# GpSimd makes two of the three gated-value additions, and every engine's program is reordered

## The chip, the cores and the metric

The kernel runs on one core of a Trainium2 chip. The metric is device time in microseconds (us) for one launch, of which several runs were taken; the profile is one further execution. Engines are called as the profile does: PE (TensorE, with PEld for its weight loads), DVE (VectorE), ACT (ScalarE), POOL (GpSimd) and SP (SyncE, which here only issues DMAs).

## The reference

128 sequences of 64 tokens, 128 features each, pass through two transformer layers with residuals. All of it is float32.

- a: `x += softmax(q kT) v`, one head of width 128, with q from the layer norm of x and k, v from the context.
- b and z: `x += moe_attention(layernorm(x))`. 8 heads of width 64 and 5 experts. Each token and head picks 2 of 5 experts for its value and 2 of 5 for its output.
- c: 16-head cross attention on the context, with its own projections and a mask.
- d: a feed-forward part with activations rounded to 8 bits, a 3-tap convolution over the sequence, SiLU and a second rounding.

The change sits in b, in how the gated value is summed over the experts:

```
xv = einsum('btd,edk->btek', x, Wv)        # 5 expert values of width 64
wv = topk_mask(gl_v, 2) * sigmoid(gl_v)    # 8 heads x 5 gates
v  = einsum('bthe,btek->bhtk', wv, xv)     # sum over the 5 experts
```

## The kernel before

The 8192 tokens are cut into 64 tiles of 128 tokens (two sequences), and each tile goes through a, b, z, c and d. The kernel is a software pipeline written by hand: every engine has one list of (lag, part), and in step n it runs its parts in the order of the list, each on tile n minus its lag. So five or six tiles are in flight. `run` unrolls the first and the last steps and loops over the rest, two steps to a loop pass, since most small buffers come in pairs. The lag only says on which tile a part works; where it stands in time is set by its place in the list. No engine overtakes within its list: a part whose wait isn't over holds all that stands behind it.

Parts wait for each other with counting semaphores: `need(engine, event, count)` waits until the event has been signalled count times, `sig` signals it. `need(.., t + 1)` asks for the same tile's result, `need(.., t)` for the previous tile's (a buffer must be free).

The gated values go like this. `b_vgates` (POOL, L330) makes 8 x 5 gates, `b_vprod` (POOL, L339) multiplies them into `b_VP`, 128 x 2560. `b_vsum` (DVE) adds in three instructions: L996 adds experts 0 and 1 to 2 and 3 (128x1024), L998 adds the two halves (128x512), L1000 adds the fifth expert and writes `b_V` (128x512). `b_values` on PE reads `b_V`. The output side is `z_prod` (POOL, L358, into `z_P`) and `z_sum` (DVE, L986, L988, L990, into `z_Z`), which PE turns in `z_turn`; ACT copies it out (`z_t`), and `z_down` multiplies it.

Other parts that the steps touch:

- PE: all products have line L606 and all transposes L609, so the tiles tell them apart. `z_turn` writes bank b1, which also holds the transposed probabilities, so it waits for `b_pt` on ACT, which empties that bank (`need(pe, "b_P", t + 2)`), besides `z_Z`. `d_turng` turns `d_g2`, `c_turn` turns `c_xn` and `cin`, `c_proj` follows on `c_XT`, `a_scores` is `a_Q` times `a_K`.
- ACT: plain copies have line L381 (`b_pt`, `c_xt`, `b_os` and others). `c_masks` is L387, `b_tanh` L423, `c_qs` L446, `d_gt` L515, `a_norm`, `b_norm` and `c_norm` L542, `d_norm` L553, `d_scale` L560. The exponentials are three parts of eight instructions, `c_exps0`, `b_exp`, `c_exps1`.
- DVE: `b_maxes` L973, `bn_x` and its like L883, `a_end` L946, `z_end` L1012, `ln_vareps` L925, `ln_negmean` L930, `b_recips` L1006, `d_gabsmax` L1045, `d_gscale` L1084 (writes `d_g2`), `b_masks` L967.
- POOL: `ln_pow` L317 makes the three reciprocal deviations of a step between `ln_vareps` and `ln_negmean`; `a_bias` L324 waits for the previous tile's `a_end`.
- SP: load, load1, store in this order. The store waits for `d_end`, and the next loads stand behind it on the queue.

Of the kernel before, what the change touches and what calls it, by code (L numbers as in the profile page):

```python
# [8 lines left out]
ALU = mybir.AluOpType  # L9
# [9 lines left out]
H0, DH, E = 8, 64, 5  # L19
# [46 lines left out]
def moe_transformer(nc, x, ctx1024, mask, w, consts, out):  # L66
# [5 lines left out]
    with ExitStack() as ctx:  # L72
# [69 lines left out]
        b_VP = sb("b_VP", [P, H0, E, DH])  # L142
        b_V = sb("b_V", [P, H0, DH + 1])
        b_max, b_E, b_PT = sb("b_max", [P, 8]), sb("b_E", [P, 512]), sb("b_PT", [P, 512])
        b_O = sb("b_O", [P, H0, DH + 1])
# [3 lines left out]
        b_V1, b_V2 = sb("b_V1", [P, H0, 2, DH]), sb("b_V2", [P, H0, DH])  # L149
# [29 lines left out]
        def need(eng, name, count):  # L179

            if not isinstance(count, int):
                eng.wait_ge(ev[name], count)
            elif count > 0:
                eng.wait_ge(ev[name], min(count, TILES))
# [16 lines left out]
        def sig(ins, name):  # L201
            return ins.then_inc(ev[name], 1)
# [85 lines left out]
        @block.gpsimd  # L288
        def _(pool):

            fills = ((c_V[:, :, :, :], 0.0),
                     (z_Z[:, XV:ZW], 0.0), (m_wo[DH:P, 2, :], 0.0), (d_XP[:, :, :], 0.0),
                     (b_V[:, :, DH:DH + 1], 1.0), (ones[:, :], 1.0), (onesb[:, :], 1.0),
                     (neground[:, :], -ROUND), (posround[:, :], ROUND), (halfneg[:, :], -0.5),
                     *((c_V[64 * b:64 * b + 64, :, b, HD:VW], 1.0) for b in range(2)))
            for n, (ap, value) in enumerate(fills):
                nc.gpsimd.memset(ap, value).then_inc(zeroed, 1)
                pool.wait_ge(zeroed, n + 1)
            pool.wait_ge(w_in, 16 * len(weights))

            def late():
                pool.wait_ge(setup_v, SETUP_BIAS)


            def rstd(s):
                def part(t, i):

                    need(pool, s + "_var", t + 1)
                    sig(nc.gpsimd.tensor_tensor(stat[s][i][:, 9:10], stat[s][i][:, 8:9], halfneg[:, :], ALU.pow),
                        s + "_rstd")  # L310
                return part

            def ln_pow(t, i):

                need_batch(pool, "ln_var", t - LN_FROM + 1)
                need_each(pool, lambda s: ln_done[s], t, -1)
                sig(nc.gpsimd.tensor_tensor(ln_r[i][:, :], ln_v[:, :], halfneg[:, 0:1].broadcast_to([P, len(LN)]),  # L317
                                            ALU.pow), "ln_rstd")

            def a_bias(t, i):  # L320

                pool.wait_ge(x_in[i], tile_dmas(t, i))
                need(pool, "a_x1", t)
                sig(nc.gpsimd.tensor_tensor(a_xb[:, :], xin[i][:, :], a_bv[:, :], ALU.add), "a_xb")  # L324

            def b_vgates(t, i):
                need(pool, "b_mask", t + 1)
                need(pool, "b_sg", t + 1)
                need(pool, "b_VP", t)
                sig(nc.gpsimd.tensor_tensor(b_wv[:, :], b_sg[:, :], b_mask[:, 0:NG], ALU.mult), "b_wv")  # L330

            def b_vprod(t, i):

                need(pool, "b_wv", t + 1)
                need(pool, "b_GX", t + 1)
                need(pool, "b_V", t)
                g = b_wv[:, :].rearrange("p (h e) -> p h e", e=E).unsqueeze(3).broadcast_to([P, H0, E, DH])
                v = b_GX[:, 2 * NG:].rearrange("p (e k) -> p e k", e=E).unsqueeze(1).broadcast_to([P, H0, E, DH])
                sig(nc.gpsimd.tensor_tensor(b_VP[:, :, :, :], g, v, ALU.mult), "b_VP")  # L339

            def b_coef(t, i):

                need(pool, "b_recip", t + 1)
                need(pool, "b_mask", t + 1)
                need(pool, "z_ZP", t)
                sig(nc.gpsimd.tensor_tensor(b_cf[:, :].rearrange("p (h e) -> p h e", e=E),  # L346
                                            b_mask[:, NG:2 * NG].rearrange("p (h e) -> p h e", e=E),
                                            b_r[:, :].unsqueeze(2).broadcast_to([P, H0, E]), ALU.mult), "b_cf")

            def z_prod(t, i):  # L350

                need(pool, "b_cf", t + 1)
                need(pool, "b_OS0", t + 1)
                need(pool, "b_OS1", t + 1)
                need(pool, "z_Z", t)
                a = b_O[:, :, 0:DH].unsqueeze(1).broadcast_to([P, E, H0, DH])
                c = b_cf[:, :].rearrange("p (h e) -> p e h", e=E).unsqueeze(3).broadcast_to([P, E, H0, DH])
                sig(nc.gpsimd.tensor_tensor(z_P[:, :, :, :], a, c, ALU.mult), "z_ZP")  # L358

            def c_bias_add(t, i):  # L360
                need(pool, "z_x2", t + 1)
                need(pool, "c_x3", t)
                sig(nc.gpsimd.tensor_tensor(c_xb[:, :], x2[i][:, :], c_bias[:, :], ALU.add), "c_xb")  # L363

            rstd_x3 = rstd("x3")
            run(pool, [
                (3, b_vgates), (3, b_vprod), (1, a_bias), (5, c_bias_add), (2, ln_pow), (3, b_coef), (3, z_prod),
                (5, rstd_x3)], {2: late})

        @block.scalar  # L370
        def _(act):
# [185 lines left out]
            def d_scale(t, i):  # L557
# [5 lines left out]
            a_norm, b_norm = norm_of(0, xin, a_xn, "a_xn", "a_T"), norm_of(1, x1, b_xn, "b_xn", "b_T")  # L563
            c_norm, d_norm = norm_of(2, x2, c_xn, "c_xn", "c_T"), norm("x3", x3, d_xn, "d_xn", "d_q2")
            c_exps0, c_exps1, c_pt0, c_pt1 = c_exps(0, c0), c_exps(1, c1), c_pt(0, c0), c_pt(1, c1)
            run(act, [
                (5, d_scale), (2, b_ks), (1, a_exp), (5, d_xt), (4, c_exps0), (2, b_exp), (4, c_exps1), (2, b_pt),
                (1, a_pt), (4, c_pt0), (3, z_t), (3, c_masks), (4, c_pt1), (5, d_tanh), (2, b_os), (4, c_ot),
                (0, a_xt), (1, b_norm), (-1, a_norm), (3, c_norm), (1, b_xt), (3, c_xt), (0, a_qkvs), (1, b_gxs),
                (3, c_qs), (5, d_gt), (1, b_tanh), (3, c_vs), (1, b_qs), (1, b_sigmoid), (4, d_norm)])  # L570

        @block.tensor
        def _(pe):
# [218 lines left out]
            def c_down(t, i):  # L792
# [7 lines left out]

            c_turnp0, c_turnp1 = c_turnp(0, c0), c_turnp(1, c1)
            run(pe, [
                (3, c_turnp0), (1, b_turnp), (2, z_turn), (0, a_mix), (3, c_turnp1), (2, z_down), (3, c_values),
                (1, b_values), (3, c_turno), (-1, a_turn), (3, c_down), (0, b_turn), (-1, a_proj), (2, c_turn),
                (0, b_gatevals), (2, c_proj), (-1, a_scores), (4, d_turng), (0, b_queries), (0, b_keys),
                (4, d_down), (2, c_scores), (3, d_turn), (0, b_scores), (-1, a_turnp), (3, d_hidden)], {-1: late_sums, 0: late_taps, 1: late_rest, 2: late_end})

        @block.vector
        def _(dve):
            dve.wait_ge(w_first, 16 * len(first_weights))  # L810
            dve.wait_ge(zeroed, 12)
            v = nc.vector
# [179 lines left out]

            def b_vsum(t, i):
                need(dve, "b_VP", t + 1)
                need(dve, "b_O", t)
                sig(v.tensor_tensor(b_V1[:, :, :, :], b_VP[:, :, 0:2, :], b_VP[:, :, 2:4, :], ALU.add), "b_V1")  # L996
                need(dve, "b_V1", t + 1)
                sig(v.tensor_tensor(b_V2[:, :, :], b_V1[:, :, 0, :], b_V1[:, :, 1, :], ALU.add), "b_V2")  # L998
                need(dve, "b_V2", t + 1)
                sig(v.tensor_tensor(b_V[:, :, 0:DH], b_V2[:, :, :], b_VP[:, :, 4, :], ALU.add), "b_V")  # L1000

            def b_recips(t, i):
                need(dve, "b_OS0", t + 1)
# [82 lines left out]
            def d_end(t, i):  # L1086
# [9 lines left out]
            d_rsc = clipped(4, QCLIP, 0, "d_am", "d_rs", "d_q3")  # L1096
            d_rcp = inverse(3, 4, "d_rs", "d_sc", "d_q2")
            d_grsc = clipped(12, 2 * QCLIP, 8, "d_gam", "d_grs", "d_gq")
            d_grcp = inverse(11, 12, "d_grs", "d_gsc", "d_g2")
# [4 lines left out]
            aggr_x, aggr_x1, aggr_x2, aggr_x3 = aggr_to(0), aggr_to(1), aggr_to(2), aggr("x3")  # L1104
            vareps_x3 = vareps("x3")
            run(dve, [
                (2, b_maxes), (-1, bn_x), (3, z_sum), (2, b_vsum), (3, z_end), (1, a_end), (3, bn_x2), (1, bn_x1),
                (4, c_recips), (-1, aggr_x), (3, aggr_x2), (1, aggr_x1), (4, c_normalise), (1, ln_vareps),
                (5, d_silu), (2, b_recips), (1, ln_negmean), (5, d_gabsmax), (4, c_end), (4, bn_x3), (5, d_grsc),
                (4, aggr_x3), (4, vareps_x3), (5, d_grcp), (5, d_gcoef), (5, d_gscale), (1, b_compare),  # L1110
                (3, c_spread), (1, b_ranks), (4, nmr_x3), (1, b_masks), (4, d_absmax), (4, d_rsc), (4, d_rcp),
                (0, a_max), (5, d_end), (4, d_unscale), (3, c_max0), (3, c_max1), (0, a_recip)], {-1: late_sums, 0: late_quant, 1: late_copies, 2: late_rest})


# [45 lines left out]
```

## Time and profile before

| what | value |
|---|---|
| runs, median (lowest to highest) | 1399.74 us (1398.57 to 1402.97), 3 runs |
| profiled execution, its own time | 1403.01 us |
| its span | 1400.9 us |
| mean granted TensorE clock, share of full | 0.976 |
| PE busy | 1213.6 us, 87% |
| DVE busy | 1075.5 us, 77% |
| ACT busy | 1054.6 us, 75% |
| POOL busy | 763.0 us, 54% |

The span is the profiled stretch from the first to the last instruction; the execution's own time lies around it. Busy shares are of the span; PE's are modelled, since matmuls are pipelined. In the timeline rows below the first number is the start in us, the second the stretch from the first start to the last end of the group, then engine, line, operation, written tile <- read tiles, shapes and the count; brackets give the engine's idle time before the group and what ended it. Buffer numbers are left out of names, and a tile's name can stand for one of several (`z` for `z_1`, `x` for `x2`, `bank` for any PSUM bank).

### The profile page before, as it was taken

To read this page: it belongs to the slowest core of one execution; us is meant where nothing else is said; L and a number is where in the kernel's file an instruction comes from. 1 tells how busy PE (TensorE), PEld (TensorE's weight loads), DVE (VectorE), ACT (ScalarE), POOL (GpSimd) and SP (SyncE) were. 2 spreads that over 40 slices of the span, in tenths; PEclk is the share of its full clock that TensorE was granted. 3 is DMA by queue.
4 is the path that set the end of the run, shared out by engine and by line. 5 is a ranking of instruction groups with operands and counts; after the bars stand their busy time and mean duration, and the time that the engine had idled before them with its cause. 6 is when DMAs were issued, how large, how long until landed. Compare 5 with 4: busy or idle time off the path is not lost. (4 is left out here: it accounts for less than half of the span.)

```text
span 1400.9 us, 41209 instructions
## 1 busy us (share of the span) xinstructions
PE 1213.6 (87%) x12884; PEld 877.0 (63%) x12884; DVE 1075.5 (77%) x3314; ACT 1054.6 (75%) x3778; POOL 763.0 (54%) x532
## 2 busy tenths in 40 slices
PE   1688989999899999989998999989899999989876
PEld 1566666666666666666666666666666666666642
DVE  4458778878878887887788788878878887888862
ACT  1458877887887788788778878877887887788752
POOL 1455565565556556555655665565566556556620
PEclk9879999999999999999999999999999999999986
DMA  2000000000000000000000000000000000000000
GB/s 79 8 13 9 17 11 14 15 15 7 15 15 11 11 15 15 7 15 15 13 9 15 15 7 15 15 13 9 15 15 8 15 15 15 7 15 11 10 3 6
DMA packets 42417, 19.51 MB, mean 14 GB/s; under 512 B 6853, under 2 KB 41991, under 8 KB 42378
## 3 DMA queue, kind: packets, MB, share of 16 engines
q1 hardware_dynamic: 40938, 18.20, 4.6%
q10 hardware_dynamic: 1440, 0.83, 0.2%
q8 instruction: 20, 0.33, 0.1%
q14 instruction: 19, 0.16, 0.0%
HBM read 14.82 MB, written 4.19 MB: 14 GB/s over the span
## 5 line engine op out<-in xcount | busy, mean ns | idle before, releaser
L358 POOL TENSOR_TENSOR z_P<-b_O,b_cf 128x2560 f32<-128x2560 f32 x64 | 290.8, 4543 | 5.3 <-POOL b_cf L346 0.4
L339 POOL TENSOR_TENSOR b_VP<-b_wv,b_GX 128x2560 f32<-128x2560 f32 x64 | 286.7, 4479 | 5.0
L324 POOL TENSOR_TENSOR a_xb<-xin,a_bv 128x128 f32<-128x128 f32 x64 | 29.1, 455 | 428.4 <-DVE x L946 428.4
L499 ACT ACTIVATE c_E<-bank,c_max 128x64 f32<-128x64 f32 x1024 | 234.0, 425 | 1.3 <-DVE c_max L978 1.3
L606 PE MATMUL bank<-W1K,d_XP 128*128 128x512 f32 x384 | 189.0, 630 | 0.0
L381 ACT ACTIVATE b_O<-bank 128x260 f32<-128x260 f32 x128 | 42.6, 384 | 127.6 <-PE bank L606 127.6
L480 ACT ACTIVATE b_E<-bank,b_max 128x64 f32<-128x64 f32 x512 | 117.1, 423 | 7.3 <-DVE b_max L973 7.3
L606 PEld LDWEIGHTS bank<-W1K,d_XP 128*128 128x128 f32 x384 | 70.0, 196 | 79.7 <-issue 79.7
L954 DVE TENSOR_TENSOR b_cmp<-bank,b_GX 128x64 f32<-128x64 f32 (+3 forms) x256 | 56.0, 223 | 58.9 <-ACT b_GX L381 58.8
L986 DVE TENSOR_TENSOR z<-z_P 128x1280 f32<-128x1280 f32 x64 | 98.2, 1535 | 0.0
L317 POOL TENSOR_TENSOR ln_r<-ln_v,halfneg 128x3 f32<-128x3 f32 x68 | 58.7, 863 | 62.1 <-DVE ln_v L925 54.9
L381 ACT ACTIVATE c_PT<-bank 128x512 f32<-128x512 f32 x128 | 84.4, 660 | 6.2 <-PE bank L609 6.2
L609 PE MATMUL bank<-ident,z_Z 128*128 128x128 f32 x192 | 34.0, 287 | 59.1 <-ACT b_PT L381 53.1
L609 PEld LDWEIGHTS bank<-ident,c_E 128*128 128x128 f32 x512 | 62.5, 142 | 35.8 <-issue 35.8
L978 DVE TENSOR_REDUCE c_max<-bank 128x8 f32<-128x512 f32 x128 | 81.8, 680 | 2.6 <-PE bank L606 2.6
L515 ACT ACTIVATE d_GT<-bank,neground 128x512 bf16<-128x512 f32 x64 | 44.0, 687 | 48.5 <-PE bank L609 48.3
L609 PE MATMUL bank<-ident,c_E 128*128 128x128 f32 x512 | 77.1, 274 | 1.3 <-ACT c_E L499 1.3
L996 DVE TENSOR_TENSOR b_V<-b_VP 128x1024 f32<-128x1024 f32 x64 | 77.9, 1217 | 0.2 <-POOL b_VP L339 0.2
L606 PE MATMUL bank<-b_V,b_PT 64*64 64x65 f32 x2048 | 76.1, 225 | 0.5 <-issue 0.5
L606 PE MATMUL bank<-b_K,b_Q 64*64 64x64 f32 x2048 | 73.5, 221 | 1.5 <-ACT b_K L381 1.5
L1045 DVE TENSOR_REDUCE d_s<-d_xn 128x1 f32<-128x128 f32 x64 | 18.3, 286 | 72.7 <-ACT d_xn L553 72.7
L606 PE MATMUL bank<-c_V,c_PT 128*64 128x18 f32 x2048 | 72.1, 213 | 0.8 <-ACT c_PT L381 0.8
(178 smaller groups left out, 3475.6 us busy)
## 6 DMA issues: line engine op xcount, KB each, us to landing
cin<-ctx_dram SPq DMA_DIRECT2D x128, 64.0 KB, 1.9
xin<-x_dram SPq DMA_DIRECT2D x64, 64.0 KB, 1.8
out_dram<-y SPq DMA_DIRECT2D x64, 64.0 KB, 1.6
mrow<-mask_dram SPq DMA_DIRECT2D x64, 0.1 KB
w1raw<-w_dram SPq DMA_DIRECT2D x1, 256.0 KB
m_wk<-m_wk_dram ACTq DMA_DIRECT2D x1, 256.0 KB, 3.8
w2raw<-w_dram SPq DMA_DIRECT2D x1, 256.0 KB
m_wq<-m_wq_dram ACTq DMA_DIRECT2D x1, 256.0 KB, 5.4
```

The source lines that it names most:

```text
L317: sig(nc.gpsimd.tensor_tensor(ln_r[i][:, :], ln_v[:, :], halfneg[:, 0:1].broadcast_to([P, len(LN)]), ALU.pow), "ln_rstd")
L339: sig(nc.gpsimd.tensor_tensor(b_VP[:, :, :, :], g, v, ALU.mult), "b_VP")
L358: sig(nc.gpsimd.tensor_tensor(z_P[:, :, :, :], a, c, ALU.mult), "z_ZP")
L381: return sig(nc.scalar.activation(o, i_, ACT.Copy), name)
L480: last = nc.scalar.activation(b_E[:, g * SEQ:(g + 1) * SEQ], b0[:, g * SEQ:(g + 1) * SEQ], ACT.Exp, bias=b_max[:, g:g + 1])
L499: last = nc.scalar.activation(c_E[:, h, g % J4, g // J4, :], bk[:, g * SEQ:(g + 1) * SEQ], ACT.Exp, bias=c_max[:, h, g:g + 1])
L606: return nc.tensor.matmul(o, l, r, start=start, stop=stop)
L609: return nc.tensor.transpose(o, a, ident[:, :])
L954: v.tensor_tensor(b_cmp[:, :, 0:E - d, d - 1], raw[:, :, d:E], g[:, :, 0:E - d], ALU.is_gt)
L978: sig(v.tensor_reduce(c_max[:, b, :], bk[:, :].rearrange("p (j k) -> p j k", j=J1), AX, ALU.max, negate=True), f"c_max{b}")
L986: sig(v.tensor_tensor(z_1[:, :, :, :], z_P[:, :, 0:4, :], z_P[:, :, 4:8, :], ALU.add), "z_1")
L996: sig(v.tensor_tensor(b_V1[:, :, :, :], b_VP[:, :, 0:2, :], b_VP[:, :, 2:4, :], ALU.add), "b_V1")
```

## The change

The second and third addition become a new POOL part, `b_vadd`, and `b_vsum` on DVE keeps the first. `b_vadd` stands directly behind `b_vprod` in POOL's circle of parts. DVE's first addition now waits for the previous tile's `b_V` and no longer for `b_O`, for which the last addition on POOL waits. The lists of POOL, ACT, PE and DVE are all replaced. Where all the lags of a stretch rise by one and it stands at the list's other end, only the place where a step is cut has moved. SP's list is not changed.

```diff
+            def b_vadd(t, i):
+
+                need(pool, "b_V1", t + 1)
+                sig(nc.gpsimd.tensor_tensor(b_V2[:, :, :], b_V1[:, :, 0, :], b_V1[:, :, 1, :], ALU.add), "b_V2")
+                need(pool, "b_V2", t + 1)
+                need(pool, "b_O", t)
+                sig(nc.gpsimd.tensor_tensor(b_V[:, :, 0:DH], b_V2[:, :, :], b_VP[:, :, 4, :], ALU.add), "b_V")
...
             run(pool, [
-                (3, b_vgates), (3, b_vprod), (1, a_bias), (5, c_bias_add), (2, ln_pow), (3, b_coef), (3, z_prod),
-                (5, rstd_x3)], {2: late})
+                (2, b_vadd), (4, c_bias_add), (0, a_bias), (1, ln_pow), (2, b_coef), (2, z_prod), (4, rstd_x3),
+                (1, b_vgates), (1, b_vprod)], {2: late})
...
             run(act, [
-                (5, d_scale), (2, b_ks), (1, a_exp), (5, d_xt), (4, c_exps0), (2, b_exp), (4, c_exps1), (2, b_pt),
-                (1, a_pt), (4, c_pt0), (3, z_t), (3, c_masks), (4, c_pt1), (5, d_tanh), (2, b_os), (4, c_ot),
-                (0, a_xt), (1, b_norm), (-1, a_norm), (3, c_norm), (1, b_xt), (3, c_xt), (0, a_qkvs), (1, b_gxs),
-                (3, c_qs), (5, d_gt), (1, b_tanh), (3, c_vs), (1, b_qs), (1, b_sigmoid), (4, d_norm)])
+                (2, b_ks), (4, c_masks), (4, c_qs), (0, a_norm), (4, c_vs), (5, d_norm), (5, d_scale), (1, a_exp),
+                (2, b_qs), (5, d_xt), (4, c_exps0), (2, b_exp), (4, c_exps1), (2, b_pt), (4, c_pt0), (1, a_pt),
+                (3, z_t), (4, c_pt1), (5, d_tanh), (2, b_os), (4, c_ot), (1, b_norm), (0, a_xt), (1, b_xt),
+                (3, c_norm), (0, a_qkvs), (1, b_gxs), (1, b_tanh), (3, c_xt), (5, d_gt), (1, b_sigmoid)])
...
             run(pe, [
-                (3, c_turnp0), (1, b_turnp), (2, z_turn), (0, a_mix), (3, c_turnp1), (2, z_down), (3, c_values),
-                (1, b_values), (3, c_turno), (-1, a_turn), (3, c_down), (0, b_turn), (-1, a_proj), (2, c_turn),
-                (0, b_gatevals), (2, c_proj), (-1, a_scores), (4, d_turng), (0, b_queries), (0, b_keys),
-                (4, d_down), (2, c_scores), (3, d_turn), (0, b_scores), (-1, a_turnp), (3, d_hidden)], {-1: late_sums, 0: late_taps, 1: late_rest, 2: late_end})
+                (4, c_scores), (5, d_turn), (2, b_scores), (5, d_hidden), (4, c_turnp0), (2, b_turnp),
+                (1, a_turnp), (3, z_turn), (4, c_turnp1), (1, a_mix), (3, z_down), (4, c_values), (2, b_values),
+                (0, a_turn), (4, c_turno), (4, c_down), (1, b_turn), (0, a_proj), (1, b_gatevals), (5, d_turng),
+                (3, c_turn), (1, b_keys), (3, c_proj), (5, d_down), (1, b_queries), (0, a_scores)], {0: late_sums, 1: late_taps, 2: late_rest, 3: late_end})
...
             def b_vsum(t, i):
                 need(dve, "b_VP", t + 1)
-                need(dve, "b_O", t)
+                need(dve, "b_V", t)
                 sig(v.tensor_tensor(b_V1[:, :, :, :], b_VP[:, :, 0:2, :], b_VP[:, :, 2:4, :], ALU.add), "b_V1")
-                need(dve, "b_V1", t + 1)
-                sig(v.tensor_tensor(b_V2[:, :, :], b_V1[:, :, 0, :], b_V1[:, :, 1, :], ALU.add), "b_V2")
-                need(dve, "b_V2", t + 1)
-                sig(v.tensor_tensor(b_V[:, :, 0:DH], b_V2[:, :, :], b_VP[:, :, 4, :], ALU.add), "b_V")
...
             run(dve, [
-                (2, b_maxes), (-1, bn_x), (3, z_sum), (2, b_vsum), (3, z_end), (1, a_end), (3, bn_x2), (1, bn_x1),
-                (4, c_recips), (-1, aggr_x), (3, aggr_x2), (1, aggr_x1), (4, c_normalise), (1, ln_vareps),
-                (5, d_silu), (2, b_recips), (1, ln_negmean), (5, d_gabsmax), (4, c_end), (4, bn_x3), (5, d_grsc),
-                (4, aggr_x3), (4, vareps_x3), (5, d_grcp), (5, d_gcoef), (5, d_gscale), (1, b_compare),
-                (3, c_spread), (1, b_ranks), (4, nmr_x3), (1, b_masks), (4, d_absmax), (4, d_rsc), (4, d_rcp),
-                (0, a_max), (5, d_end), (4, d_unscale), (3, c_max0), (3, c_max1), (0, a_recip)], {-1: late_sums, 0: late_quant, 1: late_copies, 2: late_rest})
+                (2, b_vsum), (3, z_end), (-1, bn_x), (1, a_end), (3, bn_x2), (1, bn_x1), (4, c_recips),
+                (3, aggr_x2), (-1, aggr_x), (1, aggr_x1), (4, c_normalise), (1, ln_vareps), (5, d_silu),
+                (1, ln_negmean), (2, b_recips), (5, d_gabsmax), (5, d_grsc), (4, c_end), (5, d_gcoef), (5, d_grcp),
+                (5, d_gscale), (4, bn_x3), (1, b_compare), (4, aggr_x3), (4, vareps_x3), (1, b_ranks),
+                (3, c_spread), (1, b_masks), (4, nmr_x3), (4, d_absmax), (4, d_rsc), (4, d_rcp), (0, a_max),
+                (4, d_unscale), (0, a_recip), (3, c_max0), (5, d_end), (3, c_max1), (1, b_maxes), (2, z_sum)], {-1: late_sums, 0: late_quant, 1: late_copies, 2: late_rest})
```

## Rows read from the trace of the kernel before

**Rows 1.** PE's timeline of one step, 704 to 725 us.

```profile
704.21 0.52 PE L609 MATMUL bank<-ident,z_Z 128*128 128x128 f32 x3 [0.90 <-ACT b_PT L381]
...
705.31 0.94 PE L606 MATMUL bank<-m_wo,z_ZT 128*128 128x128 f32 x6
...
707.22 1.15 PE L606 MATMUL bank<-b_V,b_PT 64*64 64x65 f32 x32
...
711.01 0.27 PE L609 MATMUL bank<-ident,c_xn 128*128 128x128 f32 x1
...
711.91 0.45 PE L606 MATMUL bank<-c_XT,c_wq 128*128 128x128 f32 x2
...
713.19 0.66 PE L609 MATMUL bank<-ident,d_g 128*128 128x128 f32 x4
713.68 1.06 PE L606 MATMUL bank<-b_XT,m_wq 128*128 128x128 f32 x8
...
724.47 0.52 PE L609 MATMUL bank<-ident,z_Z 128*128 128x128 f32 x3 [0.90 <-ACT b_PT L381]
```

**Rows 2.** The list of waits, whole span: us in total, times, longest us.

```profile
PEld bank L609 <- DVE z_Z L990: 72.3, 63, 1.8
...
PE bank L609 <- ACT b_PT L381: 53.1, 58, 1.6
```

**Rows 3.** ACT's timeline of the same step, 705 to 725 us.

```profile
705.15 0.29 ACT L387 ACTIVATE c_ng<-mrow 1x128 bf16<-1x128 uint8 x1
...
710.03 0.48 ACT L542 ACTIVATE a_xn<-xin,ln_n,ln_r 128x128 f32<-128x128 f32 x1
...
711.43 0.38 ACT L381 ACTIVATE c_XT<-bank 128x256 f32<-128x256 f32 x1 [0.38 <-PE bank L609]
...
712.84 0.37 ACT L446 ACTIVATE c_Q<-bank,c_bq 128x128 f32<-128x128 f32 x1
713.89 0.69 ACT L515 ACTIVATE d_GT<-bank,neground 128x512 bf16<-128x512 f32 x1 [0.68 <-PE bank L609]
714.47 0.23 ACT L423 ACTIVATE b_th<-b_GX 128x40 f32<-128x40 f32 x1
...
723.61 0.72 ACT L381 ACTIVATE b_PT<-bank 128x512 f32<-128x512 f32 x1
```

**Rows 4.** DVE's timeline of the same step, 706 to 725 us.

```profile
706.44 0.29 DVE L1012 TENSOR_TENSOR x<-bank,x 128x128 f32<-128x128 f32 x1
...
709.43 0.16 DVE L930 SCALAR_TENSOR_TENSOR ln_n<-ln_mv,ln_r 128x3 f32<-128x3 f32 x1
709.51 0.68 DVE L1045 TENSOR_REDUCE d_s<-bank 128x1 f32<-128x512 f32 x1
...
711.47 0.74 DVE L1084 TENSOR_SCALAR d_g<-bank,d_s 128x512 f32<-128x512 f32 x1
...
720.72 0.29 DVE L883 BATCH_NORM_STATS2 st_x<-xin 128x6 f32<-128x128 f32 x1 [0.63 <-DMA cin<-ctx_dram]
720.92 1.47 DVE L986 TENSOR_TENSOR z<-z_P 128x1280 f32<-128x1280 f32 x1
...
723.29 0.49 DVE L990 TENSOR_TENSOR z_Z<-z 128x320 f32<-128x320 f32 x1
```

**Rows 5.** Groups of instructions: busy us, mean ns of one | idle before, releaser.

```profile
L998 DVE TENSOR_TENSOR b_V<-b_V 128x512 f32<-128x512 f32 x64 | 44.3, 692 | 2.2
...
L324 POOL TENSOR_TENSOR a_xb<-xin,a_bv 128x128 f32<-128x128 f32 x64 | 29.1, 455 | 428.4 <-DVE x L946 428.4
```

**Rows 6.** POOL's timeline, in the same step and near the end of the span.

```profile
716.49 4.48 POOL L339 TENSOR_TENSOR b_VP<-b_wv,b_GX 128x2560 f32<-128x2560 f32 x1
...
1326.73 4.48 POOL L339 TENSOR_TENSOR b_VP<-b_wv,b_GX 128x2560 f32<-128x2560 f32 x1
```

**Rows 7.** Stretch d_gabsmax to d_gscale: length, DVE's busy time on statistics, clock, DMA, GB/s.

```profile
709.51:711.47 1.96, 0.63 (x3) 1.00 0.00 0
```

**Rows 8.** DVE's timeline near the end of the span.

```profile
1330.43 2.13 DVE L986 TENSOR_TENSOR z<-z_P 128x1280 f32<-128x1280 f32 x1
```

## The prediction

> **What bounds the kernel now.** I read the table of busy shares first: PE is the busiest engine, and none is full. So a ring of waits sets the step, and the question is which. PE's timeline shows it: a step runs from one z_turn to the next, 704.21 to 724.47, 20.26 us, and the longest gap, 0.90 us, stands right before z_turn [rows 1]. The list of waits names two releasers for it, DVE's z_Z ahead of the weight load and ACT's b_PT ahead of the matmul [rows 2]. The ends decide: z_Z is done at 723.29 + 0.49 = 723.78, b_pt at 723.61 + 0.72 = 724.33, and z_turn starts 0.14 us after the second [rows 1, 3, 4]. So ACT releases it.
>
> Call a z_turn's start Z (here 704.21). Before b_pt, ACT runs with almost no idle time back to d_gt, which waited for PE (0.68 us) and started at 713.89 [rows 3]. What it waited for is d_turng, 713.19 to 713.85 [rows 1], and PE comes there in list order from z_turn. The ring has two legs. **Leg 1**, PE and what feeds it: Z to d_gt's start, 9.68 us. **Leg 2**, ACT: d_gt to the next z_turn, 10.58 us. Only what changes a leg changes the time.
>
> **The moved additions.** DVE loses two instructions of 0.692 us, 1.38 us a step [rows 5]. On POOL no addition of 128x512 is shown. In proportion to the product of 128x2560 it would take 4.48 / 5 = 0.90 us, in proportion to the addition of 128x128 4 x 0.455 = 1.82 [rows 5, 6]. A line through both gives 0.455 + 384 x (4.48 - 0.455) / 2432 = 1.09, which I take: 2.2 us for two, bounds 1.8 and 3.6. They lie between DVE's first addition and b_values. I put the end of that first addition at about Z - 0.1: z_sum now follows b_maxes at the end of DVE's list, and both together take some 4 us. So b_V is there at about Z + 2.2, while b_values started at 707.22, Z + 3.0 [rows 1]. The other work ahead of b_values hides them, with 0.8 us to spare. POOL has room: a_bias sat idle 428.4 us over 64 steps, waiting for a_end [rows 5]. Cost 0. Without that cover b_values would move by the excess, and with it b_os, c_ot and leg 1.
>
> DVE gains little on leg 1. z_end needs z_down, which ends at 705.31 + 0.94 = 706.25, and started at 706.44 [rows 1, 4]. With the additions gone it can start 0.03 us behind z_down, so 0.16 us sooner.
>
> **DVE's order.** bn_x, which stood before z_sum, now stands between z_end and a_end: 0.20 us from its start to the next [rows 4] on the way to ln_vareps. With the 0.16 that is +0.04 for ln_negmean. b_recips now stands behind ln_negmean and before d_gabsmax; I take 0.25 us for it, between ln_negmean's 0.16 and bn_x's 0.29 [rows 4]. Three statistics instructions leave the stretch from d_gabsmax to d_gscale, 0.63 us busy [rows 7], about 0.43 when what overlaps their neighbours is taken off. So d_g2, ready at 711.47 + 0.74 = 712.21 or Z + 8.00 [rows 4], comes at 8.00 + 0.04 + 0.25 - 0.43 = Z + 7.86.
>
> **PE's order.** c_turn, c_proj and a_scores move behind d_turng, which stood at Z + 8.98. c_proj started at Z + 7.70 with c_turn's 0.22 ahead of it, so PE could start d_turng at Z + 7.48, or 7.7 since a_xt now stands behind b_norm on ACT and a_proj waits some 0.2 for it [rows 1]. d_g2 comes later, so d_turng starts at Z + 7.92. c_turn follows after 0.49 (713.19 to 713.68), and c_xt 0.42 after c_turn's start (711.01 to 711.43) [rows 1, 3]: Z + 8.83. c_xt now stands before d_gt and takes 0.38 less 0.10 of overlap (d_gt runs 0.69, and the next starts 0.58 after it) [rows 3]. So d_gt starts at Z + 9.11 in place of 9.68: **leg 1: -0.57**.
>
> **ACT's order.** Behind d_gt stood b_tanh, c_vs, b_qs, b_sigmoid, d_norm, d_scale, b_ks, a_exp, d_xt, the exponentials, b_pt. Now c_masks, c_qs and a_norm stand in this leg too, and b_tanh is out; b_qs and b_ks only swap. By their times 0.29 + 0.37 + 0.48 - 0.23 = +0.91; if each overlaps its neighbour by 0.10, +0.71 [rows 3]. I take **+0.81**. b_qs now runs late, just ahead of b_scores, so that b_max and b_exp come out nearly together: +0.04, bounds 0 and 0.2.
>
> **Edits at nothing.** d_end moves behind c_max0, so SP's store, the two transfers of load and the two of load1 behind it are issued later by about one c_max. bn_x, whose wait for cin they ended, now has all of z_sum and the wait for z_down more; if that didn't do, the old idle of 0.63 us would be back [rows 4]. POOL's circle is as before except for the additions, and a_bias waits for the same a_end. ln_pow needs ln_v at about Z + 4.2, after b_vadd, c_bias_add and a_bias end near Z + 3.1. a_turnp, a_mix and c_turno swap places within PE's waits.
>
> **Sum.** -0.57 + 0.81 + 0.04 = +0.28 us a step, times 64: +18 us. Against the profiled execution, 1403.0, that is 1421; the median of the runs is 3.3 lower, so **1418 us**. Bounds: with d_turng as soon as PE can (leg 1 -0.79), leg 2 at +0.71 and no wait of b_exp, -0.08 or 1395; with leg 1 at -0.4 (longer waits on DVE), leg 2 at +0.91 and b_exp at +0.2, +0.71 or 1445.
>
> **Rivals.** *z_Z is what releases z_turn* (faster). For it: the weight load's row, 72.3 us over 63 times [rows 2]. Then moving bn_x and its DMA wait away pays: DVE was free 0.63 us before 720.72, at 720.09, and z_sum started at 720.92 [rows 4]: 0.83 a step, 53 us, 1347. Against it: z_Z is done 0.55 us before b_pt. Also, b_VP on POOL ran until 720.97 [rows 6], and where z_sum's first addition met a running b_VP it took 2.13 us in place of 1.47 and ended 1.35 after b_VP did at 1331.21 [rows 4, 6, 8]: it stood until POOL was done. My chain has b_VP some 0.6 us sooner, so the gain would be 38 us, 1362. The Trainium skill (SBUF — State Buffer, Who interferes with whom) says that a VectorE instruction with two SBUF inputs and a GpSimd instruction that reads SBUF block each other for a whole instruction, first come first; the trace agrees, 2.13 against 1.47. By that rule, with b_VP no sooner than now, this rival gains nothing. Chance 0.18.
>
> *d_g2 is not late* (no change). If short DVE instructions take less than I gave them, PE's place decides and the sum is the lower bound, 1395, to about 1402 with leg 2 at its middle. Chance 0.16.
>
> *b_values waits for b_V* (slower still). If an addition on POOL takes over 1.5 us, the cover of 0.8 is gone. At 1.82 b_V comes at about Z + 3.65, 0.65 us late, all on leg 1: 42 us more, 1460. Against it: the 1.09 of the line. The Trainium skill (GPSIMD Engine Reference, Engine selection) advises against elementwise work on GpSimd, about two times slower with two inputs. By it an addition would take 1.38 (an estimate), b_V would come at Z + 2.8, still ahead of b_values; no run here shows it yet. Chance 0.08.
>
> **How the numbers follow.** About 0.3%, 4 us, is what a measurement of this kernel tells from no change. The forecast has 0.58, of which 0.03 lies within 4 us; the first rival 0.18, faster; the second 0.16, of which 0.04 faster; the third 0.08, slower. So faster 0.22, same 0.15, slower 0.63. The range 1385 to 1446 holds the forecast's bounds and the second rival and leaves out most of the first and the third; the forecast's own is 1395 to 1445.
>
> **What would show it.** Right: a step near 20.5 us, z_turn still released by ACT's b_pt, d_gt about 0.5 us sooner after z_turn, c_masks, c_qs and a_norm between d_gt and d_norm with little idle time on ACT, bn_x without a DMA wait, POOL's additions near 1.1 us and no wait for b_V before b_values. Wrong: z_turn released by z_Z with a shorter step (first rival), d_turng straight behind b_gatevals (second), b_values idle before b_V (third), or z_sum or b_masks stretched beside POOL.

## The result and the profile after

The changed kernel takes **1390.51 us** (median of 5 runs, 1389.20 to 1392.83), the kernel before 1399.11 in runs beside it. The ratio is 0.9937, with a 95% interval of 0.9918 to 0.9956: **8.6 us faster**. The forecast was 1418, slower. The time lies inside the forecast's range of 1385 to 1446, but it is faster where slower was forecast.

A group of the changed kernel's page (most lines of the changed file stand 8 below those of before, the last ones 4; the additions on POOL are L353 and L356, and both take the same):

```profile
L353 POOL TENSOR_TENSOR b_V<-b_V 128x512 f32<-128x512 f32 x64 | 81.3, 1271 | 280.3 <-DVE b_V L1004 280.3
```

By the page DVE is busy for 980.6 us and POOL for 918.4: about 95 us of DVE's work went and 155 us of POOL's came. An addition takes 1.27 us on POOL and took 0.692 on DVE [rows 5]: 1.84 times as long. The Trainium skill (GPSIMD Engine Reference, Engine selection) says about two times; the trace agrees, and what that costs is shown by the first two experiments.

PE's timeline, from one z_turn to the next but one:

```profile
697.96 0.52 PE L617 MATMUL bank<-ident,z_Z 128*128 128x128 f32 x3 [0.70 <-ACT b_PT L389]
...
705.75 0.65 PE L617 MATMUL bank<-ident,d_g 128*128 128x128 f32 x4
...
718.27 0.52 PE L617 MATMUL bank<-ident,z_Z 128*128 128x128 f32 x3 [0.70 <-ACT b_PT L389]
...
721.28 1.15 PE L614 MATMUL bank<-b_V,b_PT 64*64 64x65 f32 x32
...
725.22 0.84 PE L614 MATMUL bank<-m_wg,b_XT 128*128 128x400 f32 x2
725.89 0.60 PE L617 MATMUL bank<-ident,d_g 128*128 128x128 f32 x4
...
738.37 0.52 PE L617 MATMUL bank<-ident,z_Z 128*128 128x128 f32 x3 [0.70 <-ACT b_PT L389]
```

ACT's timeline of the second of these steps; the first row belongs to the step before:

```profile
706.94 0.68 ACT L523 ACTIVATE d_GT<-bank,neground 128x512 bf16<-128x512 f32 x1
...
727.04 0.68 ACT L523 ACTIVATE d_GT<-bank,neground 128x512 bf16<-128x512 f32 x1
...
728.21 0.29 ACT L395 ACTIVATE c_ng<-mrow 1x128 bf16<-1x128 uint8 x1
...
729.05 0.57 ACT L389 ACTIVATE c_V<-bank 64x128 f32<-64x128 f32 x2
...
737.60 0.63 ACT L389 ACTIVATE b_PT<-bank 128x512 f32<-128x512 f32 x1
```

Two things are to be seen. z_turn is still released by ACT's b_pt, which ends 0.14 us before it (738.23 to 738.37). And the steps come in pairs, 20.31 and 20.10 us. So they did before, and the prediction worked from the shorter one alone [rows 1]. This is the step ahead of it, PE and then ACT, in the trace of the kernel before:

```profile
683.76 0.52 PE L609 MATMUL bank<-ident,z_Z 128*128 128x128 f32 x3 [0.90 <-ACT b_PT L381]
```

```profile
693.55 0.69 ACT L515 ACTIVATE d_GT<-bank,neground 128x512 bf16<-128x512 f32 x1 [0.67 <-PE bank L609]
```

With these the legs can be told as means of a pair:

| | before | after | change | forecast |
|---|---|---|---|---|
| leg 1, z_turn to d_gt | 9.79, 9.68: 9.74 | 8.98, 8.77: 8.88 | -0.86 | -0.57 |
| leg 2, d_gt to z_turn | 10.66, 10.58: 10.62 | 11.33, 11.33: 11.33 | +0.71 | +0.85 |
| step | 20.36 | 20.21 | -0.15 | +0.28 |

Over 64 steps -0.15 is -9.6 us, against the -8.6 measured. Over some 46 steps in the middle of each span the mean step is 20.39 us before and 20.21 after, so the pair shown is a fair sample.

DVE's timeline; the first two rows belong to the step from 697.96, the others to the step from 718.27:

```profile
703.52 0.65 DVE L1049 TENSOR_REDUCE d_s<-bank 128x1 f32<-128x512 f32 x1
...
704.94 0.75 DVE L1088 TENSOR_SCALAR d_g<-bank,d_s 128x512 f32<-128x512 f32 x1
...
716.92 1.22 DVE L1004 TENSOR_TENSOR b_V<-b_VP 128x1024 f32<-128x1024 f32 x1
720.34 0.29 DVE L1016 TENSOR_TENSOR x<-bank,x 128x128 f32<-128x128 f32 x1 [2.20 <-PE bank L614]
...
720.76 0.35 DVE L954 SCALAR_TENSOR_TENSOR x<-bank,a_small,a_xb 128x128 f32<-128x128 f32 x1
...
723.43 0.16 DVE L938 SCALAR_TENSOR_TENSOR ln_n<-ln_mv,ln_r 128x3 f32<-128x3 f32 x1 [0.38 <-POOL ln_r L317]
723.54 0.20 DVE L1010 RECIPROCAL b_r<-b_O 128x8 f32<-128x8 f32 x1
723.66 0.64 DVE L1049 TENSOR_REDUCE d_s<-bank 128x1 f32<-128x512 f32 x1
...
724.97 0.75 DVE L1088 TENSOR_SCALAR d_g<-bank,d_s 128x512 f32<-128x512 f32 x1
...
736.62 0.49 DVE L998 TENSOR_TENSOR z_Z<-z 128x320 f32<-128x320 f32 x1
```

Where the additions stood, DVE now waits 2.20 us for z_down: they had filled an idle stretch. z_Z is done at 737.11, 1.12 us before b_pt ends (738.23), and the step did not follow it.

POOL's timeline in that step:

```profile
718.22 1.27 POOL L353 TENSOR_TENSOR b_V<-b_V 128x512 f32<-128x512 f32 x1 [4.36 <-DVE b_V L1004]
719.57 1.27 POOL L356 TENSOR_TENSOR b_V<-b_V,b_VP 128x512 f32<-128x512 f32 x1
```

b_V is there at 720.84 and b_values starts at 721.28: 0.44 us to spare, where the prediction had 0.8. In the other step of the pair only 0.17 us are left (b_V at 700.80, b_values at 700.97).

### The profile page after: what moved, and what is told of

The parts are those of the page before. It is cut to its first block, busy times and chain, and to the rows that moved or that the text cites. A ratio compares the mean times of both kernels' runs of the same rounds, so it can differ in the third digit from the quotient of the medians.

```text
span 1390.5 us, 41163 instructions
## 1 busy us (share of the span) xinstructions
PE 1194.2 (86%) x12884; PEld 881.1 (63%) x12884; DVE 980.6 (71%) x3186; ACT 1055.4 (76%) x3778; POOL 918.4 (66%) x660
## 4 chain that ended last, share of the span: by engine, by line
POOL 34%; issue 31%; DVE 11%; ACT 11%; PE 10%; POOLq 1%; SPq 1%; ACTq 1%; DVEq 0%; DMA 0%
POOL b_VP L339 10%; POOL z_P L366 10%; PE bank L614 8%; POOL b_V L353 6%; POOL ln_r L317 4%; DVE z L994 3%; DVE b_V L1004 2%; DVE z L996 2%; PE bank L617 1%; POOL c_xb L371 1%; POOL st_x L309 1%; ACT d_xn L561 1%; ACT b_Q L442 1%; ACT b_xn L550 1%; ACT a_P L481 1%
## 5 line engine op out<-in xcount | busy, mean ns | idle before, releaser
L353 POOL TENSOR_TENSOR b_V<-b_V 128x512 f32<-128x512 f32 x64 | 81.3, 1271 | 280.3 <-DVE b_V L1004 280.3
L507 ACT ACTIVATE c_E<-bank,c_max 128x64 f32<-128x64 f32 x1024 | 227.8, 381 | 1.2 <-DVE c_max L986 1.2
L1016 DVE TENSOR_TENSOR x<-bank,x 128x128 f32<-128x128 f32 x64 | 18.7, 292 | 142.3 <-PE bank L614 142.3
L488 ACT ACTIVATE b_E<-bank,b_max 128x64 f32<-128x64 f32 x512 | 111.8, 332 | 4.1 <-DVE b_max L981 4.1
L986 DVE TENSOR_REDUCE c_max<-bank 128x8 f32<-128x512 f32 x128 | 86.4, 676 | 2.4 <-PE bank L614 2.4
L356 POOL TENSOR_TENSOR b_V<-b_V,b_VP 128x512 f32<-128x512 f32 x64 | 81.2, 1269 | 7.2 <-POOL b_V L353 4.3
L614 PEld LDWEIGHTS bank<-b_K,b_Q 64*64 64x64 f32 x2048 | 66.5, 134 | 30.4 <-issue 30.4
L389 ACT ACTIVATE c_PT<-bank 128x512 f32<-128x512 f32 x128 | 78.4, 613 | 5.3 <-PE bank L617 5.3
```

What stands on the lines that cost most here:

```text
L353: sig(nc.gpsimd.tensor_tensor(b_V2[:, :, :], b_V1[:, :, 0, :], b_V1[:, :, 1, :], ALU.add), "b_V2")
L389: return sig(nc.scalar.activation(o, i_, ACT.Copy), name)
L488: last = nc.scalar.activation(b_E[:, g * SEQ:(g + 1) * SEQ], b0[:, g * SEQ:(g + 1) * SEQ], ACT.Exp, bias=b_max[:, g:g + 1])
L507: last = nc.scalar.activation(c_E[:, h, g % J4, g // J4, :], bk[:, g * SEQ:(g + 1) * SEQ], ACT.Exp, bias=c_max[:, h, g:g + 1])
L614: return nc.tensor.matmul(o, l, r, start=start, stop=stop)
L986: sig(v.tensor_reduce(c_max[:, b, :], bk[:, :].rearrange("p (j k) -> p j k", j=J1), AX, ALU.max, negate=True), f"c_max{b}")
```

## The experiments

The theory after the result: the new order alone makes the gain, through leg 1, and the additions are hidden. The main rival: DVE's lighter load makes it.

**1. The additions back on DVE, in the new order.**

```diff
-                (2, b_vadd), (4, c_bias_add), (0, a_bias), (1, ln_pow), ...
+                (0, a_bias), (4, c_bias_add), (1, ln_pow), ...
```

`b_vsum` is that of the kernel before, and a_bias stands ahead of c_bias_add again.

> The changed kernel's order with the second and third addition back on DVE, and a_bias ahead of c_bias_add on POOL as before. Theory of the two legs (z_turn to d_gt through PE and DVE, d_gt to the next z_turn on ACT): DVE stands idle for 2.17 us before z_end in the changed kernel, so 1.38 us of additions fit there and no leg changes: 1390 us, within 4. Rival, that the gain comes from the 1.38 us a step which DVE no longer works: the gain is lost, 1399 us or more.

Measured: 1394.72 us, ratio 0.9948 (0.9936 to 0.9960). The median lies 0.7 us above the expected 1390 within 4, with the kernel before at 1401.41 beside it; the interval overlaps that of the whole change, 0.9937 (0.9918 to 0.9956). One step of this kernel on PE, DVE and POOL:

```profile
694.70 0.52 PE L609 MATMUL bank<-ident,z_Z 128*128 128x128 f32 x3 [0.71 <-ACT b_PT L381]
...
715.16 0.52 PE L609 MATMUL bank<-ident,z_Z 128*128 128x128 f32 x3 [0.71 <-ACT b_PT L381]
```

```profile
695.50 0.69 DVE L1000 TENSOR_TENSOR b_V<-b_V,b_VP 128x512 f32<-128x512 f32 x1
696.93 0.29 DVE L1012 TENSOR_TENSOR x<-bank,x 128x128 f32<-128x128 f32 x1 [0.74 <-PE bank L606]
...
698.90 0.17 DVE L925 TENSOR_SCALAR ln_v<-ln_mv 128x3 f32<-128x3 f32 x1
```

```profile
699.28 0.86 POOL L317 TENSOR_TENSOR ln_r<-ln_v,halfneg 128x3 f32<-128x3 f32 x1 [0.56 <-DVE ln_v L925]
```

With both additions in its list DVE still waits 0.74 us for z_down, and ln_vareps ends 4.37 us after z_turn, as it does in the longer step of the changed kernel (4.36). So the rival falls: DVE's lighter load is not what gains.

The order makes most of the gain by the whole times, but not all of it by the steps: their means are 20.39 us before, 20.29 here and 20.21 in the changed kernel. The pair here is 20.46 and 20.13, against 20.31 and 20.10. What the longer step loses lies on POOL, where ln_pow starts 0.21 us behind the end of ln_vareps (699.07 to 699.28) in place of 0.08. This kernel differs there in two things, the additions and the place of a_bias; which of them it is was not tried.

**2. The additions on POOL, in the old order.**

```diff
-                (3, b_vgates), (3, b_vprod), (1, a_bias), ...
+                (3, b_vgates), (3, b_vprod), (3, b_vadd), (1, a_bias), ...
```

`b_vadd` and the short `b_vsum` are those of the changed kernel.

> The order of before with only the two additions moved to POOL, right behind b_vprod. Theory of the two legs: at the measured 1.27 us each b_V comes about 3.15 us after z_turn, 0.15 to 0.2 later than b_values started; z_end comes 0.16 sooner. Leg 1 changes by -0.1 to +0.2 us a step: 1393 to 1412 us, likeliest 1402. Rival, that freeing DVE is what gained: 1390 us or less.

Measured: 1417.64 us, ratio 1.0118 (1.0103 to 1.0132), 16 us slower; the expectation of 1393 to 1412 missed. One step on DVE, POOL and PE:

```profile
707.14 0.30 DVE L891 BATCH_NORM_STATS2 st_x<-xin 128x6 f32<-128x128 f32 x1 [0.97 <-DMA cin<-ctx_dram]
...
710.13 1.22 DVE L1004 TENSOR_TENSOR b_V<-b_VP 128x1024 f32<-128x1024 f32 x1
...
713.32 0.35 DVE L954 SCALAR_TENSOR_TENSOR x<-bank,a_small,a_xb 128x128 f32<-128x128 f32 x1 [0.25 <-DVE x L1016]
```

```profile
711.43 1.27 POOL L353 TENSOR_TENSOR b_V<-b_V 128x512 f32<-128x512 f32 x1 [4.54 <-DVE b_V L1004]
712.78 1.27 POOL L356 TENSOR_TENSOR b_V<-b_V,b_VP 128x512 f32<-128x512 f32 x1
```

```profile
710.55 0.52 PE L617 MATMUL bank<-ident,z_Z 128*128 128x128 f32 x3 [0.90 <-ACT b_PT L389]
...
714.14 1.15 PE L614 MATMUL bank<-b_V,b_PT 64*64 64x65 f32 x32 [0.51 <-issue]
```

The wait bears the label "issue", but the ends name it: b_V is done at 714.05, b_values starts 0.09 later, 3.59 us after z_turn instead of 3.01 [rows 1]. Here bn_x holds z_sum for its DMA, so DVE's first addition ends 0.80 us after z_turn; in the changed order it ends 0.13 before it (718.14 to 718.27). This is the third rival's mechanism, and moving bn_x away is what keeps it out of the change (experiment 9 has it back).

**3. Two parts out of leg 2.** After, with c_masks and a_norm moved on ACT to where it waits for b_values, 2.12 us a step.

```diff
-                (2, b_ks), (4, c_masks), (4, c_qs), (0, a_norm), (4, c_vs), ...
+                (2, b_ks), (4, c_qs), (4, c_vs), ...
...
-                (5, d_tanh), (2, b_os), ...
+                (5, d_tanh), (3, c_masks), (0, a_norm), (2, b_os), ...
```

> The changed kernel with c_masks and a_norm moved on ACT from between d_gt and d_norm to the 2.1 us in which ACT waits for b_values. Theory of the two legs: leg 2 loses 0.20 + 0.39 = 0.59 us a step, and PE's wait of 0.70 before z_turn is long enough to give it: 38 us less than the changed kernel, 1352 us (1347 to 1362). Rival, that PE's own work or ACT's sum of work sets the step: less than a quarter of that, 1381 to 1391 us.

Measured: 1383.97 us, ratio 0.9874 (0.9860 to 0.9888): faster, but only some 9 us below the changed kernel by the two ratios, where 38 were expected. ACT's timeline shows what is late next:

```profile
722.18 0.50 ACT L561 ACTIVATE d_xn<-x,st_x 128x128 f32<-128x128 f32 x1 [0.30 <-DVE st_x L915]
```

d_norm now waits for a statistic that passes through POOL behind z_prod, in 59 of the 64 steps and for 17.7 us in all (2 steps and 0.8 us in the changed kernel). The theory from here on: a third leg runs from ln_negmean by b_recips, b_coef, z_prod and rstd_x3 to d_norm, and it had been hidden by the two parts.

**4. d_turng late again.** After, with the three PE parts back ahead of d_turng and c_xt back ahead of a_qkvs on ACT.

```diff
-                ... (0, a_proj), (1, b_gatevals), (5, d_turng),
-                (3, c_turn), (1, b_keys), (3, c_proj), (5, d_down), (1, b_queries), (0, a_scores)]
+                ... (0, a_proj), (3, c_turn), (1, b_gatevals), (3, c_proj), (0, a_scores),
+                (5, d_turng), (1, b_keys), (5, d_down), (1, b_queries)]
```

> The changed kernel with PE's c_turn, c_proj and a_scores back ahead of d_turng, and c_xt back ahead of a_qkvs on ACT. Theory of the two legs: d_turng starts some 1.5 us later, d_gt 1.0 to 1.2 later, leg 2 as in the changed kernel or 0.2 more: 64 to 90 us more than 1390, 1455 to 1480 us. Rival, that the place of d_turng on PE does not matter, since PE waits elsewhere in any case: 1385 to 1400 us.

Measured: 1541.74 us, ratio 1.1004 (1.0982 to 1.1027), more than expected. One step on PE and ACT:

```profile
702.52 0.52 PE L617 MATMUL bank<-ident,z_Z 128*128 128x128 f32 x3 [0.67 <-ACT b_PT L389]
...
724.14 0.52 PE L617 MATMUL bank<-ident,z_Z 128*128 128x128 f32 x3 [0.71 <-ACT b_PT L389]
```

```profile
712.59 0.69 ACT L523 ACTIVATE d_GT<-bank,neground 128x512 bf16<-128x512 f32 x1 [0.72 <-PE bank L617]
```

In this step, at the full clock, leg 1 is 10.07 and leg 2 11.55 us, 21.62 in all. The step of the changed kernel in the same place of its pair (from 718.27, with ln_negmean at Z + 5.16 in both) has 8.77 and 11.33, 20.10 in all. So the edit costs 1.52 us, and 1.30 of it lies in leg 1: what stands ahead of d_turng decides that leg. Over 64 steps 1.52 would be 97 us and 1488; the other 54 us I put down to a fall of the clock (mean granted clock 0.935 in the profile, 0.972 in the changed kernel's), told at the end.

**5 to 8. The third leg.** To kernel 3, four edits: a_xt ahead of b_norm on ACT (5); b_recips ahead of ln_negmean on DVE, so that z_prod starts sooner (6); both (7); both, with the additions on DVE and POOL's list as in experiment 1 (8).

```diff
-                ... (1, b_norm), (0, a_xt), (1, b_xt),
+                ... (0, a_xt), (1, b_norm), (1, b_xt),
...
-                (1, ln_negmean), (2, b_recips), (5, d_gabsmax), ...
+                (2, b_recips), (1, ln_negmean), (5, d_gabsmax), ...
```

> e3_two_out with a_xt ahead of b_norm on ACT, where ACT waits. Theory of the third leg (e3 gained only 9 of 38 us because d_norm then waits for x3's statistics: ln_pow, b_cf, z_P of 4.5 us and rstd_x3 in POOL's order): a_proj comes 0.2 us sooner, which does not lie on that chain: 1384 us, within 4. Rival, that leg 1 through PE still sets the step: 0.15 us a step less, 1374 us.

> e3_two_out with b_recips ahead of ln_negmean on DVE, so that b_cf and z_P on POOL start sooner. Theory of the third leg: z_P and rstd_x3 come 0.3 us sooner, d_norm as well, until c_vs on ACT holds it: 1368 us (1362 to 1374). Rival, that POOL's chain is not what holds d_norm: 1384 us, within 4.

> e3_two_out with both edits, a_xt ahead of b_norm and b_recips ahead of ln_negmean. Theory of three legs: with POOL's chain shorter, ACT's list and leg 1 count again, and a_xt's 0.1 to 0.2 us a step is added to what b_recips gives: 1360 us (1354 to 1370). Rival, that the two edits act on the same wait: no better than the better of the two alone, 1368 us or more.

> e7_both with the second and third addition back on DVE (and a_bias ahead of c_bias_add on POOL). Theory of legs: the additions lie on no leg on either engine, so as e7_both within 6 us. Rival, that GpSimd's part is worth something once the lists are better: 10 us or more above e7_both.

| kernel | us | ratio (95% interval) |
|---|---|---|
| 5, a_xt first | 1383.27 | 0.9870 (0.9853 to 0.9886) |
| 6, b_recips first | 1369.61 | 0.9771 (0.9755 to 0.9787) |
| 7, both | 1364.82 | 0.9744 (0.9728 to 0.9760) |
| 8, both, additions on DVE | 1368.67 | 0.9763 (0.9747 to 0.9779) |

All four came as the third leg says. Kernel 5 gains nothing on kernel 3, since leg 1 is not what d_norm waits for. Kernel 6 gains 14 us on it, and the wait is gone from ACT's timeline (it is left in 2 steps, 0.7 us in all):

```profile
716.50 0.49 ACT L561 ACTIVATE d_xn<-x,st_x 128x128 f32<-128x128 f32 x1
```

With that leg out of the way, a_xt's place brings a little more (4.8 us by the medians, though the intervals just meet). Kernel 7 is the fastest seen, 36 us under the kernel before and faster than both kernels of this case. One step of it on PE and ACT:

```profile
701.83 0.52 PE L617 MATMUL bank<-ident,z_Z 128*128 128x128 f32 x3 [0.70 <-ACT b_PT L389]
...
721.56 0.52 PE L617 MATMUL bank<-ident,z_Z 128*128 128x128 f32 x3 [0.70 <-ACT b_PT L389]
```

```profile
710.42 0.68 ACT L523 ACTIVATE d_GT<-bank,neground 128x512 bf16<-128x512 f32 x1
```

Leg 1 is 8.59 and leg 2 11.14 us, where the step from 718.27 of the changed kernel has 8.77 and 11.33. Kernel 8 is 3.9 us slower by the medians, with overlapping intervals, and its longer step shows the same late ln_pow as in experiment 1. So on this kernel too POOL's share in the additions is worth at most a few us.

**9. bn_x and z_sum back.** After, with DVE's list beginning as before.

```diff
-                (2, b_vsum), (3, z_end), (-1, bn_x), (1, a_end), ...
+                (2, b_maxes), (-1, bn_x), (3, z_sum), (2, b_vsum), (3, z_end), (1, a_end), ...
...
-                ... (3, c_max1), (1, b_maxes), (2, z_sum)]
+                ... (3, c_max1)]
```

> The changed kernel with bn_x back between b_maxes and z_sum, d_end left behind c_max0. Theory: cin lands 3.3 us after d_end's end, as before, but d_end now ends some 2.3 us later after z_turn, so z_sum waits about 2 us and z_Z takes the place of b_PT as what releases z_turn: 0.9 to 1.4 us a step, 1445 to 1480 us, more if the granted clock falls. Rival, that the transfer is issued early enough either way and bn_x's place is worth only its own 0.2 us: 1386 to 1405 us.

Measured: 1508.22 us, ratio 1.0748 (1.0725 to 1.0772). The expectation allowed for more than 1480 if the granted clock fell, and the clock's mean is 0.936 in the profile (0.972 in the changed kernel's). One step on PE and POOL, and on DVE the wait ahead of the next z_sum:

```profile
689.55 0.55 PE L617 MATMUL bank<-ident,z_Z 128*128 128x128 f32 x3 [1.69 <-DVE z_Z L998]
...
693.42 1.15 PE L614 MATMUL bank<-b_V,b_PT 64*64 64x65 f32 x32 [0.77 <-issue]
...
711.45 0.55 PE L617 MATMUL bank<-ident,z_Z 128*128 128x128 f32 x3 [1.98 <-DVE z_Z L998]
```

```profile
692.06 1.26 POOL L356 TENSOR_TENSOR b_V<-b_V,b_VP 128x512 f32<-128x512 f32 x1
```

```profile
708.32 0.29 DVE L891 BATCH_NORM_STATS2 st_x<-xin 128x6 f32<-128x128 f32 x1 [2.19 <-DMA cin<-ctx_dram]
```

The store and the loads behind it are issued later, cin lands later, and bn_x holds z_sum for 2.19 us instead of 0.63 [rows 4]; then z_Z does release z_turn. b_V is late as well: it is done at 693.32, and b_values starts 0.10 later, 3.87 us after z_turn, which is the third rival's mechanism again. This step kept the full clock and took 21.90 us, 1.7 over the changed kernel's mean, so the waits make most of the 118 us. That, the fall of the clock included, is what moving d_end behind c_max0 would have cost with bn_x left in its place. The two moves belong together.

## Why the prediction was wrong

The two legs and what ends them were right; the sign was lost in leg 1.

- **The failed step: d_g2 "comes at ... Z + 7.86".** It came at Z + 7.73 and 7.45, a mean of 7.59. What follows ln_negmean on DVE was mis-sized. b_recips put 0.15 us between ln_negmean and d_gabsmax, not 0.25: their starts lay 0.08 apart [rows 4] and are now 0.23 apart (723.43 to 723.66). From d_gabsmax to d_gscale it is now 1.42 and 1.31 us (703.52 to 704.94, 723.66 to 724.97) in place of 2.03 and 1.96 (the second in [rows 7]): -0.63 on the mean, not -0.43. So as much went as the three instructions were busy, and the prediction took 0.20 off for overlap. Other short instructions change places in this stretch too, so how the 0.63 divides is not shown.
- **So d_turng is not held.** It starts 0.67 us behind b_gatevals (725.22 to 725.89, and the same in the other step), as PE's list gives it: at Z + 7.79 and 7.62, a mean of 7.71 instead of 7.92. d_g2 comes just in time for it, done 0.06 us ahead in the longer step and 0.17 in the shorter. That is the second rival, given 0.16, with its sign ("d_turng straight behind b_gatevals"). It gave 1395 to about 1402. With the three parts and c_xt back in their old places leg 1 grows by 1.30 (experiment 4).
- **From d_turng to d_gt**: 1.19 forecast, 1.19 and 1.15 measured. Right.
- **Leg 2** lies at the lower bound, +0.71 and no wait of b_exp, where +0.81 and +0.04 were taken. From the start of c_masks to that of c_vs, with c_qs and a_norm between them, it is 0.84 us (728.21 to 729.05), and b_tanh's 0.13 went; what else changed along the leg cancels.
- **The base.** The step of 20.26 us was the shorter of a pair; the mean is 20.36, and leg 1's is 9.74, not 9.68.
- **ln_negmean** came +0.04 later on the mean as forecast (Z + 5.19 and 5.22 before, 5.33 and 5.16 after), but by luck, since both terms of that sum were wrong. z_end gained nothing: it starts at Z + 2.08 and 2.23 before and at 2.23 and 2.07 after. In every second step it comes 0.16 later, with DVE idle for 2.17 us as well, so the additions had not held it. bn_x cost nothing: a_end starts 0.42 us behind z_end with bn_x between them (720.34 to 720.76), and did so without it (706.44 to 706.86), since bn_x fills a wait of 0.25 that a_end has there (experiment 2).
- **The additions.** They take 1.27 us each, not 1.09, and b_V comes at Z + 2.57 and 2.84, not 2.2. They are still hidden, so the cost of 0 was right, but with 0.44 and 0.17 us of cover in place of 0.8. The third rival needed over 1.5 us for an addition in the new order; in the old one 1.27 was enough (experiment 2).
- **POOL's circle** was not "as before except for the additions": c_bias_add now stands ahead of a_bias. ln_pow starts 0.08 us behind ln_vareps as before, so nothing came of it here.
- **z_Z.** Rejected rightly: z_Z came 1.12 us before b_pt's end instead of 0.55, and z_turn stayed 0.14 behind b_pt. In experiment 9, where z_Z is late, it does release z_turn. In the step from 718.27 z_sum's first addition also met no running b_VP (which ends at 734.01, before its start at 734.24) and took 1.48 us, so the rule of the Trainium skill (SBUF — State Buffer, Who interferes with whom) had nothing to bite on here.

Together: leg 1 came 0.29 us sooner than forecast, 0.21 of it by d_turng and 0.06 by the base, and leg 2 0.14 sooner. That is 0.43 a step or 28 us, which is 1418 less 1390.

## What to carry to other kernels

When two terms of opposite sign nearly cancel, the sign hangs on the smallest terms: price each removed short instruction from its start to the next one's, over a whole period (here two steps), before choosing a side. Work moved to a slower engine is free only while the order leaves it cover: the same two additions cost 16 us in the old order and none that the times show in the new. And when one leg has been shortened, ask at once which one is next; here two parts taken off leg 2 paid for little until b_recips moved.

## What the runs showed of the hardware

In experiment 4 TensorE's granted clock fell in every third step of the span's middle, while the other two kept 1.00. Three windows of that kernel, columns as in the page (PE, PEld, DVE, ACT, POOL busy, then clock, DMA share, GB/s): a step in which it fell, five us of it, and a step with the full clock in the same place of its pair.

```profile
677.67:702.52 24.85, 21.71 (x201) 15.17 (x202) 14.92 (x50) 16.84 (x60) 16.47 (x12) 0.86 0.04 11
695.00:700.00 5.00, 5.00 (x17) 2.33 (x15) 4.33 (x5) 3.98 (x19) 0.00 (x0) 0.50 0.18 53
724.14:746.03 21.89, 18.67 (x202) 13.58 (x202) 14.92 (x50) 16.65 (x60) 14.39 (x11) 1.00 0.04 12
```

```profile
690.90 0.59 PE L614 MATMUL bank<-c_ng,onesb 1*128 1x512 bf16 x2 [0.91 <-ACT c_V L389]
...
693.59 1.98 PE L614 MATMUL bank<-b_K,b_Q 64*64 64x64 f32 x32 [0.35 <-ACT b_Q L442]
...
696.03 4.83 PE L614 MATMUL bank<-W1K,d_XP 128*128 128x512 f32 x6
...
737.40 0.59 PE L614 MATMUL bank<-c_ng,onesb 1*128 1x512 bf16 x2 [0.91 <-ACT c_V L389]
```

0.50 is the lower of the two levels, 1.2 GHz. Ahead of the fall PE had waited 0.91, 0.41 and 0.35 us. b_scores (693.59) then took 1.98 us in place of 1.15, and the six products of d_hidden 4.83 in place of 2.84. The step lasted 24.85 us and the one with the full clock 21.89, so the fall cost 3.0 us, about twice the 1.52 that the edit cost by itself. Every third of 64 steps would make 63 us, near the 54 that experiment 4 left over.

The waits alone do not tell which step falls. In the step from 724.14 PE waited 0.91, 0.40 and 0.35 us in the same places and kept its clock; in the next one it waited 0.85, 0.48 and 0.28, and the clock fell. What decides it stays open.
